# A fused Mamba and mixture-of-experts layer: the places of all operations within a step laid anew

## The edit

Only the tables change; no operation, engine or buffer does. Z_AT, S_AT and G_AT hold for chunks 0 to 5, those with LATE for chunk 6, those with LAST for chunk 7.

```diff
--- before.py
+++ after.py
@@ -57,40 +57,40 @@
 FAST = NCH - 2
 
 
-Z_AT = (15, 17, 19, 21, 24, 26, 27, 30, 32, 35, 38, 42, 44)
-S_AT = (19, 18, 21, 35, 33, 37, 36, 38, 45, 46, 46, 49, 47)
-G_AT = (29, 27, 35, 37, 39, 41, 44, 45, 47, 49, 52, 53, 55)
-
-Z_LATE = (15, 15, 17, 19, 23, 25, 27, 30, 31, 32, 35, 36, 39)
-S_LATE = (14, 20, 18, 26, 22, 29, 30, 37, 31, 37, 35, 37, 40)
-G_LATE = (25, 26, 31, 32, 33, 34, 35, 36, 37, 38, 39, 41, 41)
-Z_LAST = (18, 18, 19, 21, 23, 24, 24, 27, 28, 29, 30, 31, 36)
-S_LAST = (17, 17, 18, 21, 23, 24, 26, 28, 28, 33, 29, 35, 38)
-G_LAST = (18, 19, 23, 25, 26, 27, 28, 29, 30, 33, 35, 37, 37)
-
-
-AHEAD = dict(x_stats=3)
-
-PREP = dict(xn1=1, xn1_t=3, h_t=3, conv_1=6, conv_2=6, conv_silu=8, bc=10, rows=11, sizes=12, ends=18, softplus=21,
-            miss=23, log=24, base=24, l_zero=25, dt=26, decay_1=27, decay_2=28, decay_3=30, decay_4=30, decay_5=31)
+Z_AT = (15, 17, 20, 21, 24, 26, 27, 30, 32, 36, 39, 42, 44)
+S_AT = (16, 19, 20, 34, 38, 42, 35, 39, 43, 47, 47, 51, 47)
+G_AT = (26, 27, 35, 37, 39, 41, 44, 45, 48, 49, 52, 53, 55)
+
+Z_LATE = (15, 16, 17, 20, 21, 24, 27, 28, 32, 33, 34, 35, 39)
+S_LATE = (16, 21, 20, 24, 24, 30, 32, 33, 33, 37, 34, 40, 40)
+G_LATE = (26, 27, 31, 32, 33, 34, 35, 36, 37, 38, 39, 42, 42)
+Z_LAST = (17, 17, 18, 20, 21, 22, 24, 25, 25, 28, 29, 29, 32)
+S_LAST = (16, 17, 20, 23, 22, 25, 25, 26, 25, 32, 30, 33, 36)
+G_LAST = (17, 21, 22, 24, 26, 27, 28, 29, 31, 33, 36, 38, 38)
+
+
+AHEAD = dict(x_stats=4)
+
+PREP = dict(xn1=1, xn1_t=4, h_t=3, conv_1=6, conv_2=6, conv_silu=8, bc=10, rows=10, sizes=12, ends=16, softplus=20,
+            miss=24, log=24, base=21, l_zero=25, dt=26, decay_1=27, decay_2=27, decay_3=30, decay_4=30, decay_5=31)
 DECAYS = dict(decay_1=(0, 3), decay_2=(3, 6), decay_3=(6, 9), decay_4=(9, 12), decay_5=(12, 14))
 
-SCAN = dict(decay_end=1, gates=5, x2_start=19)
-SUMS = (24, 24, 31, 31, 35)
+SCAN = dict(decay_end=4, gates=11, x2_start=13)
+SUMS = (22, 25, 28, 30, 33)
 FIRST_START = 2
 FIRST_SUMS = tuple(2 * n + 3 for n in range(NS))
 
-HEAD = dict(x2_stats=4, x2_out=6, xn2=8, xn2_t=9, h2=10, mask=11, low=9, high=12, logits=11, n_max=12, route_exp=24,
-            route_1=24, route_2=25, route_3=28, route_5=31, route_t=31, route_out=32, weight=34, bias=32, out_1=57,
-            out_sum=60, out_2=62)
-LATE = dict(route_exp=24, route_1=25, route_2=25, route_3=26, route_5=27, route_t=29, route_out=29, weight=30,
-            bias=30, out_1=43, out_sum=43, out_2=53)
-LAST_HEAD = dict(route_exp=14, route_1=13, route_2=13, route_3=16, route_5=18, route_t=19, route_out=21, weight=21,
-                 bias=20, out_1=39, out_sum=38, out_2=40)
+HEAD = dict(x2_stats=4, x2_out=6, xn2=8, xn2_t=9, h2=10, mask=11, low=8, high=11, logits=12, n_max=12, route_exp=20,
+            route_1=24, route_2=26, route_3=28, route_5=29, route_t=32, route_out=32, weight=33, bias=34, out_1=57,
+            out_sum=60, out_2=64)
+LATE = dict(route_exp=25, route_1=25, route_2=27, route_3=27, route_5=27, route_t=28, route_out=28, weight=29,
+            bias=29, out_1=45, out_sum=47, out_2=68)
+LAST_HEAD = dict(route_exp=14, route_1=14, route_2=17, route_3=17, route_5=18, route_t=19, route_out=19, weight=20,
+                 bias=24, out_1=41, out_sum=39, out_2=46)
 
 MOMENTS = 4
-TAIL = 4
-SILU_TABLE = 2
+TAIL = 5
+SILU_TABLE = 7
 
 TIMES = {}
 for _names, _lo, _off in ((AHEAD, 2, -2), (PREP, 1, -1), (SCAN, 0, 0), (HEAD, 0, 1)):
@@ -125,7 +125,7 @@
 
 POOLED = (5, 7, 9)
 VRING = 1
-POOL_LAG = 5
+POOL_LAG = 6
 
 
 def pooled(k, q):
```

## The computation

```python
mod = (silu(c) @ wmod).reshape(4, 6, 1, 128)              # sa, ca, ga, sb, cb, gb; ga and gb kept at 0.25 or more in size
h = layernorm(x) * (1 + ca) + sa
xc = silu(conv1d(h, taps=4) + conv_b)                     # per feature, causal
dt = softplus(xc @ xdt_w.T @ dt_w.T + dt_b)
B, C = xc @ B_w.T, xc @ C_w.T                             # 16 states
state = exp(dt * A) * state + dt * B * xc                 # along the tokens
x = x + ga * (sum_n(state * C) + D * xc)
h = layernorm(x) * (1 + cb) + sb
scores = softmax(h @ gate_w.T); rw = scores of the top 2 of (scores + gate_b), 8 experts
e = silu((h @ w1 + b1) * (h @ w3 + b3)) @ w2 + b2         # each expert, 176 wide
x = x + gb * (sum_e(rw * e) + shared_expert(h))
```

## Baseline

| | |
|---|---|
| median of 3 runs | 527.5 us |
| the profiled execution | 530.1 us, span 528.3 us, mean granted clock 0.948 |
| TensorE (PE) busy | 462.1 us, 87% |
| VectorE (DVE) busy | 432.6 us, 82% |
| ScalarE (ACT) busy | 363.8 us, 69% |
| GpSimd (POOL) busy | 359.0 us, 68% |
| chain that ended last, by engine | PE 47%, ACT 13%, issue 5%, POOL 5%, DVE 4% |

### One profiled run, no edit

How to read it: one execution, slowest core, us unless ns; L and a number is a source line. 1 busy time by engine, 2 the same in 40 slices (tenths; PEclk the granted TensorE clock), 3 DMA queues, 4 the chain that set the end, 5 groups by cost and what they waited for, 6 DMA issues and landing times.

```text
span 528.3 us, 6695 instructions
## 1 busy us (share of the span) xinstructions
PE 462.1 (87%) x1786; PEld 267.0 (51%) x1786; DVE 432.6 (82%) x819; ACT 363.8 (69%) x625; POOL 359.0 (68%) x406
## 2 busy tenths in 40 slices
PE   3609648778999899989999899979998899999997
PEld 3206534455445554665556554654565546644543
DVE  2387898998989989997899799979999998754442
ACT  4495585679668965897579957896679655346542
POOL 2528978975899669965998489966996897410000
PEclk9958986988999999997999899999999999999999
DMA  6192686554245524644455534563454442000000
GB/s 199 48 335 87 207 253 262 197 187 160 105 157 202 157 105 159 180 159 156 133 184 175 180 119 160 168 184 119 146 198 136 162 167 87 20 2 0 21 0 20
DMA packets 32329, 75.26 MB, mean 142 GB/s; under 512 B 3268, under 2 KB 15508, under 8 KB 32292
## 3 DMA queue, kind: packets, MB, share of 16 engines
q1 hardware_dynamic: 31916, 74.81, 43.6%
q10 hardware_dynamic: 376, 0.03, 0.1%
HBM read 72.16 MB, written 2.62 MB: 142 GB/s over the span
## 4 chain that ended last, share of the span: by engine, by line
PE 47%; ACT 13%; issue 5%; POOL 5%; DVE 4%; DVEq 0%; POOLq 0%; ACTq 0%
PE y_bank L942 14%; ACT decay L681 8%; PE x_bank L856 4%; PE r_bank L930 4%; PE p_bank L910 3%; PE p_bank L918 3%; PE p_bank L914 3%; PE p_bank L911 3%; PE p_bank L920 3%; PE p_bank L919 3%; PE misc L869 3%; POOL hc L561 2%; ACT work L689 1%; DVE work L1177 1%; POOL acc L565 1%
## 5 line engine op out<-in xcount | busy, mean ns | idle before, releaser
L942 PE MATMUL y_bank<-work,w_sb 128*128 128x512 f32 (+1 forms) x208 | 113.5, 634 | 0.0
L561 POOL TENSOR_TENSOR hc<-h_s,c_all 128x512 f32<-128x512 f32 x77 | 99.2, 1288 | 13.3 <-DVE h_s L1168 13.3
L565 POOL TENSOR_TENSOR acc<-acc,hc 128x512 f32<-128x512 f32 x77 | 100.1, 1300 | 6.0
L1177 DVE SCALAR_TENSOR_TENSOR work<-p_bank,vec,work 128x512 f32<-128x512 f32 (+1 forms) x104 | 76.7, 737 | 28.0 <-ACT work L689 26.7
L689 ACT ACTIVATE work<-p_bank,vec 128x512 f32<-128x512 f32 (+1 forms) x104 | 70.5, 678 | 36.6 <-PE p_bank L914 36.6
L1157 DVE TENSOR_TENSOR in_bank<-u_bank,b_all 128x512 f32<-128x512 f32 x128 | 88.4, 691 | 2.0
L705 ACT ACTIVATE work<-work 128x512 f32<-128x512 f32 (+1 forms) x104 | 62.8, 625 | 36.3 <-DVE work L1186 20.6
L681 ACT ACTIVATE decay<-dt_sb,a_neg 128x512 f32<-128x512 f32 x128 | 81.1, 710 | 7.1 <-DVE dt_sb L1095 7.0
L1168 DVE TENSOR_TENSOR_SCAN h_s<-decay,carry,in_bank 128x512 f32<-128x512 f32 x64 | 81.6, 1275 | 1.1
L1168 DVE TENSOR_TENSOR_SCAN h_s<-decay,in_bank 128x512 f32<-128x512 f32 x64 | 77.7, 1214 | 4.3 <-POOL acc L556 3.3
L556 POOL TENSOR_TENSOR acc<-h_s,c_all 128x512 f32<-128x512 f32 x51 | 65.2, 1279 | 12.6 <-DVE h_s L1168 10.5
(11 more groups left out here) (155 smaller groups left out, 698.2 us busy)
## 6 DMA issues: line engine op xcount, KB each, us to landing
b_all<-bc_scratch SPq DMA_DIRECT2D x64, 512.0 KB, 4.7
c_all<-bc_scratch SPq DMA_DIRECT2D x64, 512.0 KB, 4.1
x_sb<-in_L_attn_x_dram SPq DMA_DIRECT2D x8, 256.0 KB, 4.5
out_dram<-v SPq DMA_DIRECT2D x8, 256.0 KB, 2.4
work<-in_L_ffn_w_dram SPq DMA_DIRECT2D x2, 704.0 KB, 5.2
w_sb<-in_L_ffn_w_dram SPq DMA_DIRECT2D x1, 704.0 KB, 8.3
bc_scratch<-bc_rows SPq DMA_DIRECT2D x8, 64.0 KB, 4.2
decay<-in_L_wmod_dram SPq DMA_DIRECT2D x1, 384.0 KB, 3.5
```

The source lines that it names most:

```text
L561: pool.tensor_tensor(hc[:, t % 2, :], h, c_all[:, slot(k, n), :], ALU.mult).then_inc(cmul, 1)
L565: pool.tensor_tensor(a, a, hc[:, t % 2, :], ALU.add).then_inc(acc_step, 1)
L942: pe.matmul(y_bank[:, :], w2_sb[0:m, j, :], hg[0:m, slot_of(k, q), :], start=first, stop=last)\
L1177: dve.scalar_tensor_tensor(z_sb[0:m, g % ZRING, :], p1_bank[0:m, :], vec[0:m, B1 + j:B1 + j + 1], u3[0:m, g % 2, :], ALU.add, ALU.mult).th ...
```

## Expected

TensorE and VectorE were taken to bound the repeated steps together. From 527.5 us, 8 us of wait and slow matmuls won and 2 us of table loads lost gave 521.5 us, between 511 and 534.

## Timing with the edit

The edit saved 4.1% of the run time.

The changed kernel takes 507.76 us (median of 4 runs, 507.13 to 508.54), the kernel before beside it 528.99 us: ratio 0.9589, 95% interval 0.9531 to 0.9648, so about 21 us less. The forecast was 521.5 us with a range from 511 to 534.

The account below looks back on a forecast made before the run.

Parts of the forecast that it names:

- TensorE and VectorE bound the steps, and at most 3 us a step can be won: Repeated steps: both engines bound the kernel together, and VectorE's own load leaves about 3 us a step at the most.
- The wait for rw_t: Step's end: bias matmuls wait for ScalarE's copy of the transposed router weights, 9.8 us in five times.
- that the order at the step's end takes the wait away: Step's end: last residual sum put between transposes and first user of rw_t, bias at 34; half the wait counted won.
- the sign: Whole kernel: faster by over 1% at chance 0.48, within 1% at 0.33, slower by over 1% at 0.19.
- Half of wait and slow matmuls won, 8 us: Five waits at the step's end: half of wait and slow matmuls counted as won, 5 x (1.0 + 0.6) = 8 us.
- the estimate of 1.2 us a step for the slow matmuls: Matmuls after the rw_t wait take 0.63 us, a few us later 0.40; estimated loss 1.2 us a step.
- Two table loads more a step, counted as 2 us against the change: ScalarE, decays moved to place 4: two more 1.28 us loads a step, 15.4 us in six steps, 2 us counted.
- Zero for the last two chunks: Last chunk: an expert before the wait helps, its eviction behind chunk 6's late store hurts; zero counted for the two.

## Looking back

### Why the prediction was wrong: the right wait, the wrong way out of it, and gains counted too small

The main cause of the measured 21 us (528.99 to 507.76), shown by runs: at the end of each of the five full steps TensorE hardly waits for ScalarE any more (0.3 us in all). That wait was 1.5 to 2.0 us a step, with slow matmuls behind it in four of the five, and 13.1 us came from these steps. Three new sets of places together (the order of router, bias and last residual sums at the step's end; the experts' places; and the last two decays moved behind ScalarE's first eviction of an expert), put into the kernel before without the rest, took the steps from 281.8 to 271.9 us and the kernel to 519.47 us. An eviction is ScalarE's copy of an expert's result out of the bank that TensorE needs next. The second cause is the new tables of the last two chunks: with the old ones put back there alone the kernel took 514.49 instead of 507.76 us.

- **TensorE and VectorE bound the steps, and at most 3 us a step can be won: right.** The steps fell by 2.6 us each on average, to 53.7, where TensorE is busy for 52.3 to 53.5 and VectorE for 49.3 to 52.4 us.
- **The wait for rw_t (ScalarE's copy of the transposed router weights, which the bias matmuls need) and the slow matmuls after it are what is won: right; that the order at the step's end takes the wait away: the step that failed.** The forecast gave the gain to this order (a residual sum and an expert ahead of the bias). That order alone made the kernel before slower, 535.24 us: the wait moved from the bias to the next expert, which waited 1.9 us for ScalarE's eviction. The prediction followed the wait to its first user and not to ScalarE's queue, which delayed both users: two decays, the copy, two decays, a norm, a table load and a Silu ahead of the eviction. That the sign came out right is in part luck: the move that was credited is a loss by itself, and the decays' move, which was charged with a cost, is a part of the gain.
- **Half of wait and slow matmuls won, 8 us: the mis-sized term.** The two taken whole would have been 5 x (2.0 + 1.2) = 16 us. 13.1 us were won, 7.2 us as idle time of TensorE (12.3 to 5.1) and 5.9 us as shorter busy time (269.5 to 263.6) at a granted clock that rose to 1.00 in all five steps, from 0.94 to 0.97 in four of them. So the estimate of 1.2 us a step for the slow matmuls was right (5.9 us in five); it was the halving that was not. Of the waits for ScalarE nearly all went, and 3.1 us of waits for GpSimd's products came in their place. No matmul dropped out of the program.
- **Two table loads more a step, counted as 2 us against the change: the loads came, their cost did not.** ScalarE made 49 loads instead of 37, and its busy time rose by 2 to 3.7 us a step where it had 11 to 13 us free. The two loads that came in stand after the eviction that TensorE needs first, and moving the decays behind it is worth more than they cost: with the decays put back, and so without the twelve loads of the whole kernel, the five steps were 2.7 us longer and the kernel took 513.32 us instead of 507.76.
- **Zero for the last two chunks: wrong.** The late store of chunk 6's output delayed nothing that the trace shows (ScalarE's copy for it began at 495.61 us; the last eviction of the experts' sum at 501.09, right behind the last matmuls that it waits for, which end at 501.06). The new places took waits out of this stretch: with the old ones put back it was 6.4 us longer.
- **Not in the sum at all: the first two steps, 3.4 us.** In them VectorE waited 3.3 us for GpSimd's products and 1.9 us for the softplus base before the change, and for neither after it. But these waits explain little of it: with only the decays put back they are there again (2.8 and 1.9 us), and the two steps take 89.8 us, against 92.5 before and 89.2 after. All kernels here with the new places of preparation and scan take 88.3 to 89.8 us for them, those with the old ones 90.4 to 92.5; which of these places does it stays open.

By the profiled spans the terms add up: 528.3 - 13.1 - 4.8 - 3.4 - 0.7 = 506.3 us, and the span after is 506.4. The forecast had 6 us of gain, 15.9 less than these 21.9: 5.1 from the halving in the five steps, 4.8 from the zero for the last two chunks, 4.0 from the start and the first two steps, and 2 from the table loads. The range was too narrow on the fast side because each term of gain was halved or set to zero at the same time.

That matmuls are slow behind the wait can be seen in the kernel before, after the wait that ended at 294.81 us. This is a window of 3.20 us there (start:end, length, busy us and instructions of TensorE, its weight loads, VectorE, ScalarE and GpSimd, then the granted clock, the DMA share and GB/s); the granted clock is 0.55, so most of the stretch is at the lower of the two levels (1.2 GHz), and a matmul takes 0.63 us there and 0.40 us at 300.84:

```profile
295.20:298.40 3.20, 3.20 (x8) 1.82 (x6) 2.46 (x3) 3.18 (x7) 1.88 (x2) 0.55 0.86 324
```

The Trainium skill, page "TensorE: Matmul & The Clock Gate", section "What's actually happening", says that the array's clock is gated between 1.2 and 2.4 GHz by how busy TensorE has been; this trace agrees (0.55 behind a 2 us wait, 1.00 where the wait is gone), with one exception: the step from 348.05 us had a wait of 1.94 us and kept 1.00, and there the same matmuls behind the wait took 0.39 to 0.40 us.

A table load takes 1.28 us in every kernel here, and costs no more than that: in the changed kernel the norm ends at 283.37, the load runs from 283.39, and the Silu behind it begins at 284.68 us. The Trainium skill, page "ScalarE: Activation LUTs", section "What ACT_TABLE_LOAD costs", gives the same 1283 ns but adds some 1380 ns of drain, 2.66 us a switch; here no drain shows, and the measurement decides.

What stays open: how much the experts' places are worth by themselves, since with the old ones put back (523.40 us) the kernel also gets a seventh table load a step, behind which TensorE waits in mid-step; and which of the other moved places give the 3.1 us of the five steps that the three sets together do not.

### What to carry to other kernels

Follow a wait of the busiest engine not to the instruction that released it but to the queue of the engine that ran it, and ask who else waits for that queue: reordering only the waiter moves the wait to its next request, as the new order at the step's end alone did here. Here the wait went when the late engine (ScalarE) had less to do ahead of what was waited for and the waiting engine (TensorE) had other work until then; the half that was run alone, the new order at the step's end, was a loss (535.24 us). When a change makes many such moves at once, don't halve every gain by habit: here the idle time (7.2 us in five steps) and the slow matmuls behind it (5.9 us) were won together.

### What the runs showed of the hardware that was not expected

Twelve more table loads (15.4 us of ScalarE's time) did not hold TensorE up: with them it waits for ScalarE 0.3 us in the five steps. One load a step at a bad place (between Exp and eviction, 213.50 to 214.78 us in the changed kernel with the old experts' places) stood ahead of a wait of TensorE of 1.22 us, and of 0.62 us more at the next expert; by an estimate from these times, the eviction would have ended at 214.72 us without the load's 1.28 us, and TensorE asked for the bank at 214.84. And a wait of about 1.9 us at the end of the step did not always bring the clock down: it stayed at 1.00 in one of the five steps of the kernel before, and in one of the five with the new order at the step's end alone; while with the old order put back into the changed kernel waits of 1.2 to 1.3 us were followed by a lower clock in three steps of five. The length of the wait alone does not decide it.
